# First layer's norm: the rounded tile of the next batch written by VectorE in one pass instead of by ScalarE in two

## The diff under test

`next_hi` leaves ScalarE, where it ran once ahead of the third high half of the step and once at the step's end. On VectorE it is one instruction over the whole tile, at the end of the step's program, behind the last low half, the statistics and the coefficients. Its waits and its signal to GpSimd (`norm.hi_done`) are the same, once a tile.

```diff
# ScalarE
-                def next_hi(ct, half):
-                    cols = slice(half * HALF, (half + 1) * HALF)
-                    if half == 0:
-                        act.wait_ge(x_loaded[ct], x_count(b, True))
-                        act.wait_ge(norm.chain, b * norm.CHAIN + (norm.CHAIN + 6))
-                    done = nc.scalar.activation(n_hi[:, ct, cols], x_tile(ct, True)[:, cols], ACT.Identity,
-                                                bias=norm.b[:, ct:ct + 1], scale=norm.a[:, ct:ct + 1])
-                    if half == 1:
-                        done.then_inc(norm.hi_done, 1)
...
                         item_hi(b, s, g, n)
-                    if NORM_AT <= s < NORM_AT + KT:
-                        next_hi(s - NORM_AT, 0)
                     turn_his(c, 2)
...
                         unit_his((c - 3) // 2)
-                    if NORM_AT <= s < NORM_AT + KT:
-                        ct = s - NORM_AT
-                        next_hi(ct, 1)
# VectorE
+                def next_hi(ct):
+                    dve.wait_ge(x_loaded[ct], x_count(b, True))
+                    dve.wait_ge(norm.chain, b * norm.CHAIN + (norm.CHAIN + 6))
+                    nc.vector.tensor_scalar(n_hi[:, ct], x_tile(ct, True), norm.a[:, ct:ct + 1], norm.b[:, ct:ct + 1],
+                                            ALU.mult, ALU.add).then_inc(norm.hi_done, 1)
...
                     if s == COEF_AT:
                         norm.coefficients(dve, b + 1, int(last))
+                    if NORM_AT <= s < NORM_AT + KT:
+                        next_hi(s - NORM_AT)
```

## What the kernel has to compute

```python
def layer0(x):                       # x: 8 x 512 x 32 x 32, float32
    n = group_norm(x, gn_w, gn_b)    # 32 groups
    q, k, v = split(einsum('dc,bchw->bdhw', qkv_w, n))      # 8 heads of 64
    attn = softmax(einsum('bnchw,bncyx->bnhwyx', q, k) / sqrt(512))
    o = einsum('bnhwyx,bncyx->bnchw', attn, v)
    return einsum('dc,bchw->bdhw', out_w, o) + out_b + x
def layer1(x):                       # group norm, one head of 512, 1x1 convolutions
    ...
return layer1(layer0(x))
```

## Where the time went without the edit

| what | value |
|---|---|
| time, median of 3 runs | 3496.41 us (3494.99 to 3497.3) |
| profiled execution: its own time | 3500.24 us |
| profiled execution: span | 3498.4 us |
| PE busy | 3382.5 us, 97% |
| DVE (VectorE) busy | 2067.4 us, 59% |
| ACT (ScalarE) busy | 1851.3 us, 53% |
| POOL (GpSimd) busy | 1077.9 us, 31% |

### Its profile

How to read it: one execution, slowest core, us unless ns; L and a number is a source line. 1 busy time by engine, 2 the same in 40 slices (tenths; PEclk the granted TensorE clock), 3 DMA queues, 4 the chain that set the end, 5 groups by cost and what they waited for, 6 DMA issues and landing times. The chain is left out here.

```text
span 3498.4 us, 58907 instructions
## 1 busy us (share of the span) xinstructions
PE 3382.5 (97%) x22656; PEld 3057.7 (87%) x22656; DVE 2067.4 (59%) x3491; ACT 1851.3 (53%) x3543; POOL 1077.9 (31%) x976
## 2 busy tenths in 40 slices
PE   6999999999999999999999999989999999999999
PEld 4898898898899899889889889869898999989998
DVE  2587487487488578568658748753434434344332
ACT  2588488488478578658748848832222222222221
POOL 1245145145234434424524514511120211202110
PEclk8999999999999999999999999999999999999999
DMA  6432532533434433343343253231112211122101
GB/s 262 127 95 70 158 99 77 157 84 96 133 91 103 130 93 99 93 131 98 80 150 91 75 158 90 72 108 44 67 43 67 73 49 61 43 67 73 49 25 37
DMA packets 197718, 324.88 MB, mean 93 GB/s; under 512 B 22976, under 2 KB 154176, under 8 KB 195648
## 3 DMA queue, kind: packets, MB, share of 16 engines
q1 hardware_dynamic: 197440, 321.11, 31.2%
HBM read 176.31 MB, written 44.04 MB: 63 GB/s over the span
## 5 line engine op out<-in xcount | busy, mean ns | idle before, releaser
L1071 POOL TENSOR_SCALAR probs<-probs,inverse 128x1024 f32<-128x1024 f32 x512 | 575.5, 1126 | 1127.1 <-DVE inverse L990 1127.0
L994 DVE TENSOR_TENSOR pt_lo<-turn,pt_hi 128x512 fp32r<-128x512 f32 x1024 | 700.3, 685 | 88.2 <-ACT pt_hi L886 65.3
L886 ACT ACTIVATE pt_hi<-turn 128x512 fp32r<-128x512 f32 x1024 | 611.3, 597 | 141.2 <-PE turn L753 120.9
L878 ACT ACTIVATE probs<-slot,neg_max 128x1024 f32<-128x1024 f32 x512 | 569.8, 1113 | 205.2 <-DVE neg_max L984 205.2
L753 PE MATMUL turn<-tables,probs 128*128 128x128 f32 x4096 | 619.4, 274 | 45.6 <-DVE pt_lo L994 40.0
L984 DVE TENSOR_REDUCE neg_max<-slot 128x1 f32<-128x1024 f32 x512 | 619.4, 1211 | 9.3 <-PE slot L737 7.6
L753 PEld LDWEIGHTS turn<-tables,probs 128*128 128x128 f32 x4096 | 487.0, 141 | 131.1 <-POOL probs L1071 43.2
L737 PE MATMUL slot<-k_both,q_both 128*128 128x512 f32 x2048 | 560.8, 396 | 8.8 <-DMA q_both<-pt_hi 7.5
L769 PE MATMUL mix<-pt_hi,vt 128*128 128x256 f32 x2048 | 494.7, 323 | 3.5 <-DVE pt_lo L994 2.4
L769 PE MATMUL mix<-pt_lo,vt 128*128 128x256 f32 x2048 | 410.8, 282 | 0.0
L737 PEld LDWEIGHTS slot<-k_both,q_both 128*128 128x128 f32 x2048 | 353.8, 190 | 58.9 <-DMA q_both<-pt_hi 7.7
(11 more groups left out here) (144 smaller groups left out, 6411.9 us busy)
## 6 DMA issues: line engine op xcount, KB each, us to landing
q_both<-stage SPq DMA_DIRECT2D x496, 128.0 KB, 2.4
x_in<-x SPq DMA_DIRECT2D x120, 512.0 KB, 4.1
w_qk<-w_split_dram SPq DMA_DIRECT2D x64, 512.0 KB, 3.9
w_vo<-w_split_dram SPq DMA_DIRECT2D x64, 512.0 KB, 4.9
k_both<-stage SPq DMA_DIRECT2D x496, 64.0 KB, 2.0
probs<-x SPq DMA_DIRECT2D x32, 512.0 KB, 5.2
x<-probs SPq DMA_DIRECT2D x32, 512.0 KB, 5.5
y<-x SPq DMA_DIRECT2D x32, 512.0 KB, 4.1
```

The source lines that it names most:

```text
L878: nc.scalar.activation(probs[:, k, :], slot[:, r.slot(("S", i, e)), :], ACT.Exp, bias=neg_max[:, k:k + 1], accum_out=total[:, k:k + 1]).th ...
L886: nc.scalar.activation(pt_hi[:, a], turn[:, a % 2], ACT.Copy).then_inc(turn_hi, 1)
L994: nc.vector.tensor_tensor(pt_lo[:, a], turn[:, a % 2], f(pt_hi[:, a]), ALU.subtract).then_inc(turn_lo, 1)
L1071: nc.gpsimd.tensor_scalar(probs[:, k, :], probs[:, k, :], inverse[:, k:k + 1], 1.0, ALU.mult, ALU.mult).then_inc(probs_ready, 1)
```

## A guess before measuring

TensorE was taken to bound the first layer, the change acting in its norm-step gap. A later last low tile, about +4 us, with an allowance for meeting GpSimd made about +4.5: 3501 us, range 3491 to 3513.

## Measured

About level: a run takes 0.31% more time than it did.

The changed kernel takes 3508.08 us (median of 7 runs, 3504.38 to 3513.83), the kernel before 3496.95 us in the same runs (3494.99 to 3500.51): 11.1 us more, a ratio of 1.0031 with a 95% interval of 1.0019 to 1.0043. The profiled execution is the fastest of the seven (3504.38 us), while the profiled one of the kernel before (3500.24 us) was slower than its median. So the two traces differ by 4.2 us, not by 11.1. Over the seven intervals from the first GpSimd pass of one batch to that of the next, where the change acts, they took 1951.3 us after and 1942.6 us before.

The account below looks back on a forecast made before the run.

Parts of the forecast that it names:

- TensorE bounds the first layer and waits in the norm steps for others: First layer: TensorE busy 29.84 of 30 us in ordinary steps, 24.99 around four norm steps; some 5 us gap per batch.
- the last low tile would come 0.6 us later and bring +4 us over seven batches: Fourth tile's norm: last low tile some 0.6 us later, the projection with it; about +4 us over 7 batches.
- 0.4 had been forecast: First norm step of a batch: no slack to move up, so it pays 0.4 us at once.
- not by 0.6: Fourth tile's maximum, begun at 322.58 us, was to move up about 0.6 us with the shorter ScalarE chain.
- the new pass would meet GpSimd and take longer: VectorE's new pass, 0.81 us: allowance of half a microsecond more in some steps where it meets GpSimd's 0.74 us additions.
- removing ScalarE's passes shortens the chain and the new one gives most of it back: Norm steps: turned tiles some 0.8 us earlier without ScalarE's half passes; VectorE's new pass gives back most within a step.

## Review

### Why the prediction was right in its range and wrong in its reason

**The main cause of the 11 us is TensorE's clock.** The changed kernel took 3508.08 us. With extra work for TensorE in two of its waits (eight transposes and nine products a batch), and nothing handed over earlier, it took 3493.06: 15.0 us less. The kernel before (3496.95) with the same extra work took 3497.83. So the clock costs the change about 15 us, and everything else about it is worth some 4 us of gain. In the trace the granted clock fell to 0.50, the lower of its two levels (1.2 and 2.4 GHz), in 12 spells of the first layer, seven times after TensorE's wait of 2.40 us for scaled probabilities in step 28 and five times after one of 1.97 to 2.09 us for the last low tile; before there were 2 spells. A spell is 3.4 us at half clock and so some 1.7 us of lost work (3.4 × 0.5); ten more are 17 us, of which later waits take in a part. By the Trainium skill, "TensorE: Matmul & The Clock Gate", section "What's actually happening", the array's clock is gated by how busy it has been and halves to 1.2 GHz; the 0.50 of the windows agrees.

**That TensorE bounds the first layer and waits in the norm steps for others: right.** It was busy 24.99 of 30 us there. The prediction took those 5 us as room that a change could give back or use up, and put the effect of their shape at nothing. Before, the waits of over half a microsecond made 5.6 us a batch in four pieces of 1.51, 1.51, 1.51 and 1.04 us, and mostly left the clock alone. After, they made 6.3 us in the first batch (1.26, 2.40, 0.58 and 2.08) and 5.3 to 5.8 us in the next six (mostly 1.26, 2.40 and 1.65 to 2.09): no more in sum, but in longer pieces, and the clock fell 12 times. This is the step that failed, a missing term of about 15 us.

**That the last low tile would come 0.6 us later and bring +4 us over seven batches: wrong, in size and sign, as long as the clock holds.** In the first batch, whose clock was full up to there, counted from the same instruction of step 25, GpSimd started on the first tile 0.29 us later (0.4 had been forecast) and on the fourth 0.31 us earlier (26.01 us against 26.32). The second maximum of step 28 moved up by 1.37 us, not by 0.6: what the norm steps gain adds up from one to the next, and less than half of it was counted. In the later batches, where the clock fell in step 28, GpSimd's start on the fourth tile came 22.3 to 23.1 us behind that on the first, against 22.49 in most batches before; with the extra work, and so without spells, it was 21.9 us in all eight. So where the tile did come up to 0.6 us later, it was by the clock. Without the spells a batch is some 0.5 us shorter.

**That the new pass would meet GpSimd and take longer: right.** It took 0.804 to 1.358 us, median 1.119, where 0.81 with up to half a microsecond more was allowed. It took 0.81 us with GpSimd idle. It took 1.36 when it began in the last 0.11 us of a scaling on GpSimd, behind which an addition followed at once:

```profile
303.61 1.14 POOL L1064 TENSOR_SCALAR probs<-probs,inverse 128x1024 f32<-128x1024 f32 x1
...
304.64 1.36 DVE L991 TENSOR_SCALAR n_hi<-x_in,norm_a,norm_b 128x1024 fp32r<-128x1024 f32 x1
...
304.70 0.75 POOL L1070 TENSOR_TENSOR o_mid<-o_mid,side 128x256 f32<-128x256 f32 x1
```

Here GpSimd was at work first and kept its time, and the pass was drawn out. With the pass in the middle of the step it went the other way too: a scaling that began 0.39 us behind the pass took 1.54 us instead of 1.12:

```profile
302.43 0.96 DVE L991 TENSOR_SCALAR n_hi<-x_in,norm_a,norm_b 128x1024 fp32r<-128x1024 f32 x1
302.82 1.54 POOL L1064 TENSOR_SCALAR probs<-probs,inverse 128x1024 f32<-128x1024 f32 x1
```

The Trainium skill, "SBUF — State Buffer", section "SBUF: two separate sides", has GpSimd and a VectorE instruction that runs in a two-port mode (or has two inputs in SBUF) share one pair of ports as an exclusive lock: whoever starts first holds it, and the other is blocked. The trace agrees that the later of the two is drawn out. It does not show a whole block: the pass ended 0.55 us behind the addition, less than the 0.81 us that it takes alone. In which mode it ran, no run here shows.

**That removing ScalarE's passes shortens the chain and the new one gives most of it back: right, and the sizes are 1.9 and 1.46 us a batch.** With both engines' passes in, the kernel took 3517.3 us and a batch 1.46 us more than before, in the one batch where its clock had not fallen; taking ScalarE's out of that gives 1.9 us back, against the batch of the changed kernel with the extra work, 276.8 us. The same run shows that ScalarE's removal did not make the long wait: it was 2.47 us with ScalarE as loaded as before. The late pass on VectorE makes it: GpSimd works 3.6 us on the tile behind it, and the two scalings for which TensorE waits come after that. With the pass in the middle of the step, and VectorE as loaded, that wait was 1.57 us and the kernel took 3482.94, 13.7 us less than the kernel before (3496.6 in those runs) and 10.1 us less than the changed kernel with the extra work, whose clock was full too. So the late place costs some 10 us besides the clock.

The forecast of 3501 us was low by 7. It had the sign, and the measured time lies in its range, but that was luck: its +4 us stood for a tile that came earlier, and the 15 us that made the kernel slower were not in its sum.

### What to carry to other kernels

Where TensorE bounds a kernel, do not only add its waits up: look at the longest single one, and at the granted clock in the windows behind it. A change that leaves the sum of the waits alone but gathers them can cost several times what it saves: here it saved some 4 us and lost 15, and extra work put into the waits won the 15 back. A pass whose result another engine works on for 3.6 us belongs early in the step, not behind everything else: moved to the middle, it made the changed kernel 25 us faster, some 10 of them apart from the clock.

### What was not expected of the hardware

The kernel before lost its clock in the norm steps twice in eight batches, each time after one of its 22 waits of about 1.51 us; the changed kernel lost it in seven of eight batches after the 2.40 us of step 28, and in five of seven after the wait for the last low tile: not after 1.65 and 1.82 us, but after 1.97 to 2.09. With both engines' passes it fell after 2.47 us in seven batches of eight, and never after the wait of 2.15 us for the last low tile. Nor did it fall after a wait of 2.49 us in the last batch of the changed kernel with the extra work, or after one of 2.05 us with the pass in the middle of the step. So the length of the last wait alone does not decide it; what else does was not tried. How much a spell costs depends on what follows: in the changed kernel the batch with one spell at its projection took 278.45 us, the one with a spell in step 28 only 277.39, against 276.8 with none (with the extra work in the waits).
